# Small-heads softmax attention: another order of ScalarE's copies, and two jobs of VectorE given to GpSimd

**Profiler page.** The page is one execution under the profiler, slowest core; times in us unless marked ns, Lnnn a source line. Parts: engine busy times, 40 slices in busy tenths (PEclk is TensorE's granted clock), DMA queues, the critical chain, the costliest instruction groups (busy, mean ns, idle before and its releaser), DMA issues. The chain is left out here.

```text
span 3945.8 us, 93353 instructions
## 1 busy us (share of the span) xinstructions
PE 3584.7 (91%) x28930; PEld 2967.5 (75%) x28930; DVE 2856.1 (72%) x9189; ACT 2172.8 (55%) x6677; POOL 299.6 (8%) x382
## 2 busy tenths in 40 slices
PE   6999999899999998079877889998899999999998
PEld 5888888688888886069755656665688888888887
DVE  5666666677777777556567878887877787777786
ACT  5777777677777776235444557776433333333333
POOL 0000000000000000521287000000000000000000
PEclk9999999899999999589989999999999999999999
DMA  2000000100000002422211000000200000000000
GB/s 98 0 0 0 0 0 0 38 33 11 11 11 11 11 11 97 143 92 77 73 43 37 0 20 21 21 21 19 92 12 13 8 11 13 8 13 11 11 11 9
DMA packets 56112, 109.74 MB, mean 28 GB/s; under 512 B 8368, under 2 KB 27184, under 8 KB 55728
## 3 DMA queue, kind: packets, MB, share of 16 engines
q1 hardware_dynamic: 46656, 80.72, 6.5%
q0 software_dynamic: 8464, 26.22, 2.0%
q10 hardware_dynamic: 864, 1.19, 0.1%
HBM read 72.46 MB, written 35.65 MB: 27 GB/s over the span
## 5 line engine op out<-in xcount | busy, mean ns | idle before, releaser
L639 ACT ACTIVATE c_pr<-c_sm,c_nmx 128x256 f32<-128x256 f32 x512 | 254.5, 499 | 153.5 <-DVE c_nmx L485 153.5
L127 PE MATMUL f_ps_out<-f_out_rounded,f_zgT 128*128 128x256 f32 x1024 | 310.3, 303 | 0.0
L128 PE MATMUL f_ps_out<-f_out_rest,f_zgT 128*128 128x256 f32 x1024 | 288.5, 282 | 0.0
L129 PE MATMUL f_ps_out<-f_out_rounded,f_zgT 128*128 128x256 f32 x1024 | 286.3, 280 | 0.0
L639 ACT ACTIVATE a_pr<-a_sm,a_nmx 128x128 f32<-128x128 f32 (+1 forms) x512 | 227.1, 444 | 105.9 <-DVE a_nmx L485 105.8
L485 DVE CUSTOM_DVE_ANT_0 a_sm<-a_ps_s,causal 128x128 f32<-128x128 f32 (+1 forms) x512 | 152.6, 354 | 164.3 <-PE a_ps_s L371 164.3
L2170 DVE TENSOR_TENSOR f_gv<-f_ps_v,f_gm_step 128x512 f32<-128x512 f32 x256 | 175.8, 687 | 124.9 <-PE f_ps_v L129 112.7
L2329 ACT CAST f_zgT<-f_ps_g 128x512 fp32r<-128x512 f32 x256 | 151.4, 591 | 204.8 <-PE f_ps_g L2059 204.8
L1770 ACT ACTIVATE c_pr<-c_ps_s,c_nmx 128x256 f32<-128x256 f32 x512 | 214.2, 500 | 87.5 <-DVE c_nmx L1602 87.5
L485 DVE CUSTOM_DVE_ANT_0 c_sm<-c_ps_s,c_mask 128x256 f32<-128x256 f32 x512 | 186.8, 421 | 92.0 <-PE c_ps_s L371 90.2
L2229 DVE TENSOR_TENSOR f_zgT<-f_ps_g,f_zgT 128x512 fp32r<-128x512 f32 x256 | 176.6, 690 | 77.3 <-ACT f_zgT L2329 73.6
(11 more groups left out here) (380 smaller groups left out, 11382.7 us busy)
## 6 DMA issues: line engine op xcount, KB each, us to landing
f_slot_rows<-f_run POOLq DMA_DIRECT2D x1, 9216.0 KB, 34.7
f_rows<-f_slot_rows SPq DMA_DIRECT2D x72, 128.0 KB, 2.0
f_slot_out<-f_y SPq DMA_DIRECT2D x72, 128.0 KB, 1.9
c_ctx_stage<-in_ctxT SPq DMA_DIRECT2D x32, 256.0 KB, 2.8
small<-in_f_w SPq DMA_DIRECT2D x16, 512.0 KB
x_sb<-in_x SPq DMA_DIRECT2D x8, 512.0 KB, 8.1
small<-in_c_w SPq DMA_DIRECT2D x8, 512.0 KB, 3.8
c_mask_stage<-in_mask SPq DMA_DIRECT2D x16, 256.0 KB, 3.0
```

What stands on the lines that cost most here:

```text
L127: nc.tensor.matmul(out, sh, mh, start=start, stop=False, **kw)
L128: nc.tensor.matmul(out, sh, ml, start=False, stop=False, **kw)
L129: return nc.tensor.matmul(out, sl, mh, start=False, stop=stop, **kw)
L639: last = nc.scalar.activation(pr[:, r, i, 0:n], sm[:, j, i, 0:n], ACT.Exp, bias=nmx[:, j, i:i + 1], scale=-1.0, accum_out=sums[:, r, i:i + 1])
```

**Timings so far.**

| what | us |
|---|---|
| time, median of 3 runs (lowest to highest) | 3925.12 (3923.46 to 3925.54) |
| the profiled execution: its own time | 3947.5 |
| the profiled execution: span of the profile | 3945.8 |
| PE busy over the span | 3584.7 (91%) |
| DVE busy | 2856.1 (72%) |
| ACT busy | 2172.8 (55%) |
| POOL busy | 299.6 (8%) |
| row maxima of `c1` (DVE L1602), first to last start | 2332.5 to 2744.0 |

**Task.**

```python
def _L1_xattn_ref(q, k, v, Wq, bq, Wk, bk, Wv, bv):
    B, S, D = q.shape
    H, Hd = (NUM_HEAD, HEAD)          # 16 heads of 16
    qp = jnp.einsum('bsd,ed->bse', q, Wq) + bq
    kp = jnp.einsum('bsd,ed->bse', k, Wk) + bk
    vp = jnp.einsum('bsd,ed->bse', v, Wv) + bv
    ...
    score = jnp.einsum('bhqd,bhkd->bhqk', qp, kp) / jnp.sqrt(jnp.float32(Hd))
    attn = jax.nn.softmax(score, axis=-1)
    out = jnp.einsum('bhqk,bhkd->bhqd', attn, vp)
    return out.transpose(0, 2, 1, 3).reshape(B, S, H * Hd)

x = x + _L1_xattn_ref(_layernorm(x, axis=-1), ctx_1024, ctx_1024, ...)
```

**Patch.** Four things move. On ScalarE the copy of turned head 2 stands ahead of all four exponentials (it stood behind the second), and the copy of z stands behind the first (it stood behind the third). The masking of the queries (`apart`) and the spreading of v with its bias (`fill_v`) leave VectorE's list and become GpSimd's, which so far only copied the context. GpSimd now goes through the same slots as the others, and copies the next context in slot 3.

```diff
 @block.gpsimd  (softmax)
-                def batch(b):
+                def take_context(b):
                     pool.wait_ge(ctx_in, 16 * b + 16)
                     if late(b, 1):
                         pool.wait_ge(proj, 2 * b)
                     pool.sem_inc(c.pool_waited, 1)
                     nc.gpsimd.tensor_copy(ctxT[:], ctx_stage[:]).then_inc(ctx_ready, 1)
-                batch(0)
-                with pool.Fori(1, B) as b:
-                    batch(b)
+
+                def apart(g, s, b):
+                    pool.wait_ge(qk_ready, 2 * b + s // 2 + 1)
+                    if late(g, 2):
+                        pool.wait_ge(scored, J * g - J)
+                    pool.sem_inc(c.pool_waited, 1)
+                    nc.gpsimd.tensor_scalar(split[:, s % 2, :], qk[:, s // 2, 0, :], c.half16[:, s % 2:s % 2 + 1], None,
+                                            ALU.mult).then_inc(split_ready, 1)
+
+                def fill_v(g, s, b):
+                    pool.wait_ge(v_taken, b + 1)
+                    if late(g, STEPS):
+                        pool.wait_ge(z_done, g - STEPS + 1)
+                    pool.sem_inc(c.pool_waited, 1)
+                    for i in range(ST):
+                        last = nc.gpsimd.tensor_tensor(vp[:, s, i, :, 0:HD], step_heads(v_all[:, i, :], s), step_heads(bv[:], s), ALU.add)
+                    last.then_inc(v_ready, 1)
+
+                def slot(b, s):
+                    now, one = lagged(b, s, 0, STEPS), lagged(b, s, 1, STEPS)
+                    if now:
+                        apart(*now)
+                    if one:
+                        fill_v(*one)
+                    if s == 3 and (not isinstance(b, int) or b + 1 < B):
+                        take_context(b + 1)
+
+                c.wait_weights(pool, tag)
+                pool.wait_ge(filled, 2)
+                take_context(0)
+                run_steps(pool, STEPS, slot, LAST)

 @block.vector, slot(b, s), softmax
                     if two:
                         take_odd(two[0], two[1], 3)
-                    if now:
-                        apart(*now)
-                    if one:
-                        fill_v(*one)

 @block.scalar, slot(b, s)
                 if softmax:
+                    if two:
+                        take_even(two[0], two[1], 2)
                     for j in range(J):
-                        if j == 2 and two:
-                            take_even(two[0], two[1], 2)
-                        if j == J - 1 and (at := lagged(b, s, V_LAG, STEPS)):
+                        if j == 1 and (at := lagged(b, s, V_LAG, STEPS)):
                             take_z(at[0], at[1])
                         if one:
                             exponentials(one[0], one[1], j)
```

More of the change, by code:

```diff
@@ L1581, in fill_v @@
                 for i in range(ST):
[L1582 to L1586, removed]
-                last.then_inc(v_ready, 1)
[L1589 to L1595, removed]
+                    last = nc.vector.tensor_copy(vp[:, s, i, :, 0:HD], step_heads(v_all[:, i, :], s))
+                last.then_inc(v_ready, 1)
             def row_max(g, s, j):
```

**Outcome.** Faster: a run takes 0.63% less time than it did.

| | before | after |
|---|---|---|
| time, median of 4 runs (lowest to highest), us | 3924.29 (3920.25 to 3925.54) | 3901.36 (3895.88 to 3902.83) |
| ratio, with its 95% interval | | 0.9937 (0.9925 to 0.995) |
| span of the profile, us | 3945.8 | 3898.8 |
| row maxima of `c1`, first to last start, us | 2332.5 to 2744.0 | 2313.1 to 2699.9 |

The account below looks back on a forecast made before the run. One ring through VectorE, ScalarE and TensorE was taken to pace the last softmax attention's 64 steps; 0.45 + 0.6 + 3 x 0.06 = 1.2 us a batch, times 16 batches, 20 us: forecast 3905 us, range 3892 to 3918 us.

Parts of the forecast that it names:

- the ring that was named: Last softmax attention, 64 steps: scores, row maxima, exponentials and z's copy, TensorE's turn of z, two turned heads, next scores set the pace.
- the step without a projection: Fourth step of a batch, TensorE only turns x and waits for z's copy: 0.45 us won.
- the step behind the layer statistics: The 7.09 us step, where VectorE comes late to the maxima: about 0.6 us won a batch.
- VectorE's relief: VectorE loses masking and two spreads of v, about 0.6 us a step; returns 0.6 us behind the batch's statistics.
- TensorE is full in the steps that project, an early z gives 0.06 us: Three steps of a batch also project q, k or v: TensorE has no wait there, gain about 0.06 us each.
- the 1.4 us of its wait: TensorE's wait for z's copy in the fourth step, once a batch; 0.45 us of it was to be won.
- z's copy behind the first exponential takes the wait away: Fourth step: TensorE's 1.4 us wait goes, but next scores need the last exponential, so 0.45 us is won.
- The sum: Per batch 0.45 + 0.6 + 3 x 0.06 = 1.2 us; over 16 batches 20 us.
- GpSimd holding VectorE up: Adverse case: GpSimd's SBUF accesses delay the maxima, 0.9 us a step, 58 us added, 3983 us; slower given 0.07.
- the 2.2 us: Upper bound on GpSimd's three small instructions a step, out of 6.4 us, from its 721 ns copy of 512 columns.

**Why the prediction was right, and where it was not.**

The time fell to 3901.36 us where 3905 was forecast, by the ring that was named, but one term of the sum was too small and the credit went to the wrong copy. The prediction counted, for a batch of four steps: 0.45 us in the step without a projection, 0.6 us in the step behind the layer statistics, and 0.06 us in each of the three that project (the one behind the statistics is one of them), 1.2 us in all. Steps are measured below from one start of the scores to the next.

- **Main cause.** Head 2's turned weights are copied by ScalarE ahead of the exponentials, in time in which it stood idle, and no longer between those of the second and the third head. z's copy, which comes later in ScalarE's list, is then done 4.82 us behind the scores instead of 5.11, 0.29 us earlier, and TensorE, which waited there, goes on. With this one copy moved alone a batch fell from 26.29 to 25.39 us, 0.90 of the 1.69 us that the whole change brought, and the kernel took 3908.21 us against 3927.42. Those 19.2 us (11 to 24 by the interval) are likely somewhat high, as 16 times 0.90 is 14 us. z's own move added 0.25 us a batch on top of that, and VectorE's relief 0.54.
- **"TensorE is full in the steps that project, an early z gives 0.06 us": this step failed.** Those steps fell from 6.40 to 6.12 us, 0.28 us each, in every kernel with head 2's copy moved, VectorE's list unchanged or not. The 0.06 us is the gap on the matmul row, in which the projection seemed to end at 2543.79 us and z's turn began at 2543.85. The weight load of that turn had waited 0.47 us for z's copy in the same step. The kernel before, 2530 to 2557 us (the exponentials L1770, head 2's copy L1777, the last projection group L1421, z's copy L1784, the weight load of z's turn L1481):

```profile
2540.75 1.57 ACT L1770 ACTIVATE c_pr<-c_ps_s,c_nmx 128x256 f32<-128x256 f32 x4 [1.31 <-DVE c_nmx L1602]
...
2542.19 0.60 ACT L1777 COPY c_wT<-c_ps_t 128x512 f32<-128x512 f32 x1
...
2542.76 1.03 PE L1421 MATMUL c_ps_p<-c_ctxT,c_weights_qk 128*128 128x256 f32 x4
...
2543.38 0.42 ACT L1784 COPY c_zT<-c_ps_z 128x256 f32<-128x256 f32 x1
...
2543.85 0.20 PEld L1481 LDWEIGHTS c_ps_z<-ident,c_zT 128*128 128x128 f32 x2 [0.47 <-ACT c_zT L1784]
```

Neither row had the gap right. With z early, its turn starts 0.86 us behind the start of the last projection group (2535.81 to 2536.67 us in the kernel after), inside the 1.03 us that the row shows for that group; before it was 1.09 us (2542.76 to 2543.85). The Trainium skill, Perfetto Trace Analysis, section Tensor Engine Instruction (MATMUL, LD_WEIGHTS), says that the end shown for a TensorE instruction is estimated and not observed; the trace agrees, with the 0.86 and 1.03 us. And the 0.47 us was too much: with head 2's copy alone moved, the weight load still waited 0.18 us for z, and the step was 6.11 us, as short as with no such wait. With z a whole microsecond early these steps get no shorter than that either, so z limits them no more.

- **The step without a projection: 0.45 us forecast, 0.54 measured (6.40 to 5.86), and not the 1.4 us of its wait.** The reason held: the scores there wait 0.76 us for the last exponential once z is early.
- **"z's copy behind the first exponential takes the wait away": the wait goes, but the time comes only together with the other copy.** With z's copy moved alone the kernel took 3922.59 us, 4.8 us less: ScalarE waited 0.34 us for z, the last exponential came late, the scores waited for it in every step, and the steps were 6.35 us.
- **The step behind the statistics: 0.6 us from VectorE's relief forecast, 0.53 measured.** It fell from 7.09 to 6.56 us with only the masking and the spread of v given to GpSimd, and from 7.04 to 6.51 when they were added to ScalarE's new order. In the other steps VectorE's relief gave nothing, as was forecast.
- **The sum.** ScalarE's order was put at 0.63 us a batch (0.45 and three times 0.06) and brought 1.15, nearly twice as much; VectorE's relief was put at 0.6 and brought 0.53. Together that is 1.68, and 1.69 is measured (26.29 less 24.60). Over 16 batches that would be 27 us where 20 were forecast; the first and the last steps of the stage do not follow the pattern, and from the first maximum to the last it is 24.7 us, in the time 23 (20 to 29 by its interval). So the forecast time is nearer than its working: with a term at half its size, that it came within 4 us is partly luck.
- **GpSimd holding VectorE up did not come.** VectorE's row maxima take 683 ns each before and after, its copies from PSUM 682 and 683, with GpSimd at work beside them. The Trainium skill, SBUF — State Buffer, section Who interferes with whom, says that a VectorE reduction never contends with GpSimd on this chip; the trace agrees with those 683 ns. But the maxima and the copies read PSUM. VectorE's operations that read their large inputs from SBUF (the addition to x, the layer norm, the statistics) never ran while GpSimd worked, from 2340 to 2660 us of the trace of after. Whether GpSimd would hold those up is not shown here.

**What to carry to other kernels.**

Where an engine works through a list in order and waits in the middle of it, look which item behind the wait could already run: one copy of 0.6 us put into a wait brought 14 us by the steps here, 19 by the times. Before a TensorE stretch is called full, read its weight-load row as well: the step gave back 0.28 us here, between the 0.06 us on the matmul row and the 0.47 us on the weight-load row. Neither row told it; a run with the wait taken away did. Work taken off an engine counts only in the steps in which that engine comes late, 8.7 us of some 38 here.

**What the runs showed of the hardware.**

GpSimd is not evenly slower than VectorE. The spread of v, 64 columns with two inputs, took it 323 ns against 217. The mask, 256 columns times one number a partition, took 926 ns against 343, more than its own copy of 512 columns (612 ns in the same trace). The starts agree with these durations: 0.89 us from a mask to the spread behind it (2539.15 to 2540.04 us), 0.58 us for a pair of spreads (2540.04 to 2540.62). The forecast had bounded each of the three by the 721 ns of that copy before. That was wrong for the mask, but their sum, some 1.5 us a step, stayed under the 2.2 us, and no engine was seen to wait for the results.
